# Ranking and edge programs of a two-layer graph kernel: GpSimd's loops written out, index columns read from the resident tile

## The chip, the cores and the metric

The kernel runs on one core of one Trainium2 chip (trn2). The metric is device time in microseconds (us), as the median of three runs. Engines are named as the profile names them: PE (TensorE, with PEld for its weight loads), DVE (VectorE), ACT (ScalarE), POOL (GpSimd) and SP (SyncE). GpSimd issues every indirect DMA of this kernel; SyncE issues the plain ones.

## What is computed

There are N = 50000 nodes with 256 features and E = 25000 edges (src random, dst sorted). The reference, cut to what matters:

```python
def gt_layer(edge_index, embeds, q, k, v, ln_s, ln_b):          # twice
    rows, cols = edge_index
    att = exp(clip(einsum((embeds[rows] @ q), (embeds[cols] @ k)), -10, 10))   # 8 heads
    norm = segment_sum(att, rows)[rows]
    agg = segment_sum(att / (norm + 1e-8) * (embeds[cols] @ v), rows)
    return layernorm(agg + embeds) * ln_s + ln_b

h = relu(layernorm(x))
x = x + (gt_layer(gt_layer(h @ W_P + W_P_b + W_pos)) @ inv_w + inv_b)
h = relu(layernorm(x))
H = h / |h|;  z_local = segment_sum((H @ W_gcn)[src] * dinv[src] * dinv[dst], dst) + b_gcn
out = x + l2norm(relu(z_local + beta / n * H @ (H.T @ H) @ W_V))   # edges and self loops
```

## The kernel before

The program is a chain of stages, with a barrier of all engines behind each (`phase_sems`).

- `rank_edges` sorts the edges by src. VectorE and TensorE work out, for 128 x 4 edges a step, where in the sorted list each edge belongs (`pos`, L499); GpSimd scatters the pairs (src, dst) there, four indirect DMAs a step, 49 steps (L400). A second pass over dst runs only if dst is unsorted, and here it is skipped.
- `dense_embed` works out what a node without edges gets in both layers; `unpack_lists` turns the sorted lists into the resident tiles `keyI`, `otherI` and `finI` (128 partitions x 2 lists x 196 columns, int32), one column for each group of 128 edges.
- `edge_attention` runs twice, once for each layer. One step handles ET = 4 groups of 128 edges, and there are EG = 49 steps. GpSimd gathers four tiles of source rows (`src_rows`, L1280) and four destination tiles (`dst_rows`, L1280), in layer 2 also four tiles of `x` (`x_rows<-in_x_dram`, L1280), and scatters the finished rows of the step SC = 7 (layer 2: 9) steps earlier (L1320). TensorE turns the rows, multiplies and sums over equal keys; VectorE and ScalarE do the attention and the layer norm.
- `dense_gcn` and `edge_gcn` do the same for the last stage: `g_src_rows` and `g_dst_rows` (L1887), results to `out_dram` (L1915), SC = 8.

What sets the order is the text of each engine's program. `run_steps` writes the first LO and the last steps out and puts the middle (steps 13 to 44, in `edge_gcn` 12 to 43) into a hardware loop with eight steps in its body. Because the step number is a register in the loop, GpSimd cannot name a column of `keyI` in the transfer itself. It first copies the step's four columns into a small tile with a fixed slot (`gather_idx`, L1296 and L1297; `final_idx`, L1315; `scatter_idx` and `scatter_pairs`, L396 and L397; in `edge_gcn` L1899, L1900 and L1911), waits for its own copies, and then issues the transfers from there. The slots are used again, so it also waits for the transfers that read them:

```python
pool.tensor_copy(idx[:, m % 8, 0, :], c["keyI"][:, 0, bass.ds(s * ET, ET)])                          # L1296
pool.tensor_copy(idx[:, m % 8, 1, :], c["otherI"][:, 0, bass.ds(s * ET, ET)]).then_inc(idx_ready, 1)  # L1297
pace(pool, pool_passed, idx_ready, s + 1)
pace(pool, pool_passed, emb_ready, s - 7)
gather(rrow, m % 8, table, 0, m % 8, r_loaded)
pace(pool, pool_passed, c_turned, s - 1)
gather(crow, m % 2, table, 1, m % 8, c_loaded)
```

`pace` is a wait followed by a semaphore increment. Four waits tie GpSimd to the rest: `emb_ready` (the source tiles are eight deep), `c_turned` (the destination tiles are two deep; TensorE must have turned step s - 2), `x2_ready` (layer 2, the x tiles) and `new_ready` (the rows to be scattered are done). In `edge_gcn` these are `hs_ready` and `o_ready`.

## Time and profile before

| | us |
|---|---|
| median of three runs (5108.89, 5113.4, 5114.1) | 5113.4 |
| span of the profiled execution (no other time of it is given) | 5107.2 |
| busy PE / PEld | 4068.1 (80%) / 3059.4 (60%) |
| busy DVE | 3742.1 (73%) |
| busy POOL | 2873.5 (56%) |
| busy ACT | 2796.6 (55%) |
| ranking, from the first scatter to the last | 220.5 to 522.3 |
| first attention layer, from the first gather to the last scatter | 1712.0 to 2585.1 |
| second attention layer | 2597.5 to 3730.7 |
| last edge stage | 4238.8 to 5096.1 |

The profile's span runs from the first to the last instruction; the runs' times also hold what lies around it, so the median is 6.2 us above the span. A busy time is the sum over instructions of one engine. For GpSimd the issue of an indirect DMA counts as busy; the pauses between two issues do not, and there are 2156 issues. A released wait is put down to what came last. The granted clock is TensorE's share of full speed.

### The profile page before, as it was taken

Reading aid. Unit: us, or ns where it says so; the run is one execution under the profiler, and the core shown is the slowest. Engines: PE = TensorE matmul, PEld = TensorE weight load, DVE = VectorE, ACT = ScalarE, POOL = GpSimd, SP = SyncE. Lnnn points to the kernel's source line nnn. Section 1 sums busy time; section 2 is a strip of 40 time slices with the busy share of each in tenths; the row PEclk is TensorE's granted clock in tenths of the full one; section 3 lists DMA queues with packets and bytes.
Section 4 is the critical chain, followed back from the end, with each engine's and each line's share of the span. In section 5 each row is a group of like instructions: output and inputs, shape, how many; then the busy total and the mean of one; then the engine's idle time right before and its main releaser. Section 6 shows DMA issues by size and latency. Waiting matters only on the chain. (4 is left out here: it accounts for less than half of the span.)

```text
span 5107.2 us, 82410 instructions
## 1 busy us (share of the span) xinstructions
PE 4068.1 (80%) x18257; PEld 3059.4 (60%) x18257; DVE 3742.1 (73%) x13690; ACT 2796.6 (55%) x7488; POOL 2873.5 (56%) x4025
## 2 busy tenths in 40 slices
PE   7885477778777677667649988998889997988887
PEld 2464366677666555555536666666567774666665
DVE  7996599999999566556636766766569995766665
ACT  0253477777777444434424544554479995545443
POOL 0277455555555577777667777777510005777775
PEclk9998799999999766666667887888799997998988
DMA  1132543344433222222222222222246664333332
GB/s 29 33 99 67 96 143 137 138 142 142 138 137 134 83 57 60 58 57 57 52 59 80 78 80 78 79 79 81 61 154 215 215 217 122 88 97 100 101 103 74
DMA packets 273086, 513.31 MB, mean 101 GB/s; under 512 B 88750, under 2 KB 128986, under 8 KB 272826
## 3 DMA queue, kind: packets, MB, share of 16 engines
q1 hardware_dynamic: 188154, 329.63, 20.3%
q0 software_dynamic: 84672, 181.14, 13.0%
q14 instruction: 209, 1.71, 0.1%
q8 instruction: 51, 0.84, 0.1%
HBM read 303.09 MB, written 223.76 MB: 103 GB/s over the span
## 5 line engine op out<-in xcount | busy, mean ns | idle before, releaser
L1280 POOL DMA_INDIRECT src_rows<-embed,gather_idx x392 | 402.0, 1025 | 184.0 <-issue 116.8
L1497 ACT COPY carry<-ps_a 32x136 f32<-32x136 f32 x392 | 103.6, 264 | 672.7 <-PE ps_a L1588 665.6
L1280 POOL DMA_INDIRECT dst_rows<-embed,gather_idx x392 | 376.4, 960 | 119.5 <-issue 119.5
L1083 PE MATMUL ps_x<-w2c,e1T 128*128 128x256 f32 (+1 forms) x782 | 226.0, 431 | 237.2 <-DVE x L917 236.6
L1046 PE MATMUL ps_hth<-r,rw 128*128 128x256 f32 x1564 | 376.7, 393 | 0.6 <-ACT rw L979 0.6
L1797 PE MATMUL n_ps_z<-n_wsum,n_hT 128*128 128x256 f32 x1564 | 359.3, 380 | 0.0
L1046 PEld LDWEIGHTS ps_hth<-r,rw 128*128 128x128 f32 x1564 | 313.6, 201 | 48.8 <-ACT rw L979 1.4
L1586 PE MATMUL ps_a<-vals,same_src 128*128 128x136 f32 x784 | 237.7, 396 | 104.7 <-ACT carry L1497 61.7
L1083 PEld LDWEIGHTS ps_x<-w2c,e1T 128*128 128x128 f32 (+1 forms) x782 | 152.5, 209 | 280.8 <-issue 258.3
L1797 PEld LDWEIGHTS n_ps_z<-n_wsum,n_hT 128*128 128x128 f32 x1564 | 287.4, 190 | 33.6 <-DVE n_hT L1718 0.3
L1628 PE MATMUL ps_kv<-qkv,cT 128*128 128x256 f32 x784 | 284.6, 528 | 15.0 <-DVE vals L1403 7.7
L1899 POOL COPY g_gather_idx<-keyI 128x4 int32 (+1 forms) x49 | 10.4, 213 | 507.0 <-POOLq L70 507.0
L1586 PEld LDWEIGHTS ps_a<-vals,same_src 128*128 128x128 f32 x784 | 172.3, 256 | 172.7 <-ACT carry L1497 110.8
L816 POOL COPY x<-k 128x3 f32<-128x3 f32 x131 | 24.7, 189 | 435.8 <-DVE k L902 435.8
L1320 POOL DMA_INDIRECT x_rows<-x_new,final_idx x196 | 196.2, 1001 | 127.9 <-issue 44.5
L1588 PE MATMUL ps_a<-carry,carry_to 32*128 32x136 f32 x780 | 259.5, 423 | 0.0
L1320 POOL DMA_INDIRECT embed<-e_new,final_idx x196 | 196.5, 1002 | 103.3 <-issue 44.9
L1915 POOL DMA_INDIRECT out_dram<-g_o_sb,g_final_idx x196 | 196.2, 1001 | 101.9 <-issue 44.8
L806 POOL TENSOR_TENSOR xt<-xt,bias 128x768 f32<-128x768 f32 x131 | 235.8, 1800 | 29.6 <-ACT h L999 29.6
L1377 DVE COPY cT<-ps_c 128x512 f32<-128x512 f32 x98 | 67.4, 688 | 248.7 <-PE ps_c L1573 248.4
L1573 PE MATMUL ps_c<-ident,dst_rows 128*128 128x128 f32 x392 | 81.0, 343 | 211.3 <-DMA dst_rows<-embed,gather_idx 211.3
L1628 PEld LDWEIGHTS ps_kv<-qkv,cT 128*128 128x128 f32 x784 | 213.0, 286 | 58.7 <-issue 19.1
(258 smaller groups left out, 12879.5 us busy)
## 6 DMA issues: line engine op xcount, KB each, us to landing
embed<-e SPq DMA_DIRECT2D x260, 198.0 KB, 2.8
x_rows<-x SPq DMA_DIRECT2D x130, 396.0 KB, 2.9
n_x_in<-x_rows SPq DMA_DIRECT2D x130, 396.0 KB
xt<-in_x_dram SPq DMA_DIRECT2D x130, 384.0 KB
out_dram<-n_o_sb SPq DMA_DIRECT2D x130, 384.0 KB
keys<-sorted_key_rows SPq DMA_DIRECT2D x98, 256.0 KB, 3.5
krow<-key_rows SPq DMA_DIRECT2D x49, 256.0 KB, 3.2
hrow<-key_rows SPq DMA_DIRECT2D x49, 256.0 KB, 3.5
```

What stands on the lines that cost most here:

```text
L806: pool.tensor_tensor(xs, xs, spread(c["bias2"], p, n, W), ALU.add).then_inc(xb_ready, 1)
L1046: o = pe.matmul(ps_hth[:, h, :], rw[0:p, mg % 2, j, h * P:(h + 1) * P], r[0:p, mg % 4, j, :], start=isinstance(g, int) and g == 0 and j == ...
L1083: o = pe.matmul(ps_x[0:p, j, :], e1T[:, mg % 2, j, 0:p], c["w2c"][:, :], start=True, stop=True)
L1280: pool.indirect_dma_start(tile[:, slot, j, :], None, source[:, :], bass.IndirectOffsetOnAxis(idx[:, islot, kind, j:j + 1], 0)).then_inc(lo ...
L1320: pool.indirect_dma_start(t["X2" if last else "E1"][:, :], bass.IndirectOffsetOnAxis(fidx[:, mg % 4, j:j + 1], 0), new, None, bounds_check ...
L1497: nc.scalar.copy(carry[QUAD:, j, :], ps_a[QUAD:, j, 0:VW]).then_inc(carry_ready, 1)
L1573: o = pe.transpose(ps_c[:, j, :], crow[:, mg % 2, j, 0:D], c["ident"][:, :])
L1586: o = pe.matmul(ps_a[:, j, 0:VW], S[:, p2, j, :], vals[:, p2, j, :], start=True, stop=first)
L1588: o = pe.matmul(ps_a[:, j, 0:VW], cm[QUAD:, p2, j, :], carry[QUAD:, (j - 1) % ET, :], start=False, stop=True)
L1628: o = pe.matmul(ps_kv[:, j, :, :], cT[:, j, :], wt[:, 1:3, :], start=True, stop=True)
L1797: o = pe.matmul(ps_z[0:p, mg % 2, k, :], hT[:, mg % 2, k, i, 0:p], wsum[:, i, :], start=i == 0, stop=i == 1)
L1915: pool.indirect_dma_start(t["out"][:, :], bass.IndirectOffsetOnAxis(fidx[:, mg % 4, j:j + 1], 0), o_sb[:, mg % 4, j, :], None, bounds_chec ...
```

## The change

All changes are in GpSimd's three programs, and one type. The loops and the copies go. Each indirect DMA names its index column in the resident tile, and the step number is a number when the program is written.

```diff
-        pos = sb("pos", [P, 2 * NT])
+        pos = sb("pos", [P, 2 * NT], I32)
...
-            def step(b, m, l):
-                slot = m % 2
-                if not isinstance(b, int) or b >= 2:
-                    pool.wait_ge(pair_stored[slot], dma_count(b - 2, slot, 2, 16 * ET))
-                    pool.sem_inc(pool_passed, 1)
-                pace(pool, pool_passed, pos_ready, b + 1)
-                pool.tensor_copy(idx[:, slot, :], pos[:, bass.ds(b * ET, ET)])
-                pool.tensor_copy(pay[:, slot, :, :], pairs[:, bass.ds((b - l * EG) * ET, ET), :]).then_inc(idx_ready, 1)
-                pace(pool, pool_passed, idx_ready, b + 1)
...
+            def scatter(l):
+                for b in range(l * EG, (l + 1) * EG):
+                    pool.wait_ge(pos_ready, b + 1)
+                    for j in range(ET):
+                        at = b * ET + j
+                        pool.indirect_dma_start(t["SORTED"][:, :], bass.IndirectOffsetOnAxis(pos[:, at:at + 1], 0),
+                                                pairs[:, at - l * NT, :], None).then_inc(pair_stored[b % 2], 16)
...
-            def step(s, m):
+            for s in range(STEPS):
                 if exists(s):
-                    if not isinstance(s, int) or s >= 8:
-                        if last:
-                            pool.wait_ge(x_loaded[m % 4], dma_count(s - 8, m % 4, 4, 16 * ET))
-                            pool.sem_inc(pool_passed, 1)
-                        pool.wait_ge(r_loaded[m % 8], dma_count(s - 8, m % 8, 8, 16 * ET))
-                        pool.sem_inc(pool_passed, 1)
-                    if not isinstance(s, int) or s >= 2:
-                        pool.wait_ge(c_loaded[m % 2], dma_count(s - 2, m % 2, 2, 16 * ET))
-                        pool.sem_inc(pool_passed, 1)
-                    pool.tensor_copy(idx[:, m % 8, 0, :], c["keyI"][:, 0, bass.ds(s * ET, ET)])
-                    pool.tensor_copy(idx[:, m % 8, 1, :], c["otherI"][:, 0, bass.ds(s * ET, ET)]).then_inc(idx_ready, 1)
-                    pace(pool, pool_passed, idx_ready, s + 1)
-                    pace(pool, pool_passed, emb_ready, s - 7)
-                    gather(rrow, m % 8, table, 0, m % 8, r_loaded)
-                    pace(pool, pool_passed, c_turned, s - 1)
-                    gather(crow, m % 2, table, 1, m % 8, c_loaded)
+                    need(pool, emb_ready, s - 7)
+                    gather(rrow, s % 8, table, c["keyI"], s, r_loaded)
+                    need(pool, c_turned, s - 1)
+                    gather(crow, s % 2, table, c["otherI"], s, c_loaded)
...
-                    if not isinstance(g, int) or g >= 4:
-                        pool.wait_ge(new_stored[mg % 4], dma_count(g - 4, mg % 4, 4, 16 * ET))
-                        pool.sem_inc(pool_passed, 1)
-                    pool.tensor_copy(fidx[:, mg % 4, :], c["finI"][:, 0, bass.ds(g * ET, ET)]).then_inc(fidx_ready, 1)
-                    pace(pool, pool_passed, fidx_ready, g + 1)
-                    pace(pool, pool_passed, new_ready, g + 1)
+                    pool.wait_ge(new_ready, g + 1)
```

`edge_gcn` is changed in the same way. The other engines' programs are the same.

Here is GpSimd's program in the ranking, the first body step of the loop before. The names in brackets are semaphores that it waits for; `ISA` and `REGISTER_ALU` work out addresses.

```order
L54 REGISTER_ALU [waits pair_stored1]
L396 ISA [waits pos_ready]
L396 COPY scatter_idx<-pos 128x4
L397 ISA
L397 COPY scatter_pairs<-pairs 128x8
L400 DMA sorted_pairs<-scatter_pairs,scatter_idx 50432x2 [waits scatter_idx_ready]
L400 DMA sorted_pairs<-scatter_pairs,scatter_idx 50432x2 x3
```

And two steps of it now:

```order
L390 DMA sorted_pairs<-pairs,pos 50432x2 [waits pos_ready]
L390 DMA sorted_pairs<-pairs,pos 50432x2 x3
L390 DMA sorted_pairs<-pairs,pos 50432x2 [waits pos_ready]
L390 DMA sorted_pairs<-pairs,pos 50432x2 x3
```

Both copies, the wait for them and the wait for the stored pairs are gone; the wait for the positions stays.

The second place is GpSimd in the second attention layer, one step in the loop before. Semaphores are used again from stage to stage, and the rows show the name of a semaphore's first use, so a name there says no more than that there is a wait.

```order
L1296 ISA [waits aux_ready,ones_set,onehot_used]
L1296 COPY gather_idx<-keyI 128x4
L1297 REGISTER_ALU
L1297 COPY gather_idx<-otherI 128x4
L54 REGISTER_ALU
L1280 DMA src_rows<-embed,gather_idx 128x132 [waits sel_ready,x2_ready]
L1280 DMA src_rows<-embed,gather_idx 128x132 x3
L1280 DMA dst_rows<-embed,gather_idx 128x132 [waits pairs_by_row_ready]
L1280 DMA dst_rows<-embed,gather_idx 128x132 x3
L1280 DMA x_rows<-in_x_dram,gather_idx 128x256 [waits b_ready,aux_ready]
L1280 DMA x_rows<-in_x_dram,gather_idx 128x256 x3
L1315 ISA [waits base_ready]
```

And one step now:

```order
L1269 DMA src_rows<-embed,keyI 128x132 [waits e1T_ready]
L1269 DMA src_rows<-embed,keyI 128x132 x3
L1269 DMA dst_rows<-embed,otherI 128x132 [waits seen_ready]
L1269 DMA dst_rows<-embed,otherI 128x132 x3
L1269 DMA x_rows<-in_x_dram,keyI 128x256 [waits w_ready]
L1269 DMA x_rows<-in_x_dram,keyI 128x256 x3
L1289 DMA x_rows<-x_new,finI 50000x264 [waits nmax_ready]
L1289 DMA x_rows<-x_new,finI 50000x264 x3
```

The sixteen transfers and the four waits on other engines' work are in the same order; nothing stands between them any more.

## Rows read from the trace of the kernel before

**Rows 1.** The page: its head.

```profile
span 5107.2 us, 82410 instructions
```

**Rows 2.** Stretches of four stages: us; PE, PEld, DVE, ACT, POOL busy; clock; DMA.

```profile
222.00:522.30 300.30, 211.03 (x1125) 171.86 (x1122) 238.20 (x1170) 139.12 (x230) 215.32 (x291) 0.92 0.29 81
1801.00:2524.00 723.00, 506.30 (x1646) 376.39 (x1644) 435.95 (x1317) 294.25 (x617) 519.75 (x614) 0.63 0.23 58
2757.30:3615.10 857.80, 775.24 (x2966) 541.33 (x2965) 581.35 (x1986) 428.33 (x1091) 618.02 (x726) 0.82 0.29 79
4338.00:5032.00 694.00, 630.27 (x2637) 452.15 (x2635) 460.89 (x1076) 351.05 (x902) 494.25 (x599) 0.91 0.34 98
```

**Rows 3.** Timeline of POOL, first attention layer: start, us, instruction, idle before.

```profile
1999.32 0.98 POOL L1320 DMA_INDIRECT embed<-e_new,final_idx  x1 [0.30 <-issue]
2000.28 0.22 POOL L1296 COPY gather_idx<-keyI 128x4 int32 x1
2000.40 0.29 POOL L1297 COPY gather_idx<-otherI 128x4 int32 x1
2001.64 1.01 POOL L1280 DMA_INDIRECT src_rows<-embed,gather_idx  x1 [0.95 <-POOL gather_idx L1297]
...
2011.01 0.95 POOL L1280 DMA_INDIRECT dst_rows<-embed,gather_idx  x1 [0.30 <-issue]
2011.97 0.20 POOL L1315 COPY final_idx<-finI 128x4 int32 x1
2013.13 1.03 POOL L1320 DMA_INDIRECT embed<-e_new,final_idx  x1 [0.96 <-POOL final_idx L1315]
```

**Rows 4.** Waits, first attention layer, 1950 to 2350: us, times, longest.

```profile
PE ps_c L1573 <- DMA dst_rows<-embed,gather_idx: 94.4, 23, 4.5
```

**Rows 5.** Timelines, end of the ranking: last positions, last scatter.

```profile
475.69 0.16 DVE L499 TENSOR_TENSOR pos<-sel,dup 128x4 f32<-128x4 f32 x1
521.34 0.97 POOL L400 DMA_INDIRECT sorted_pairs<-scatter_pairs,scatter_idx  x1 [0.30 <-issue]
```

**Rows 6.** Groups by line, POOL, ranking: count, busy, mean ns, idle.

```profile
L400 POOL DMA_INDIRECT sorted_pairs<-scatter_pairs,scatter_idx x196 | 196.1, 1000 | 85.9 <-issue 44.5 <-POOL scatter_pairs L397 39.3 <-DVE pos L499 1.2
```

**Rows 7.** Groups by line, POOL, second attention layer, 2592 to 3735 us.

```profile
L1320 POOL DMA_INDIRECT x_rows<-x_new,final_idx x196 | 196.2, 1001 | 127.9 <-issue 44.5 <-DVE x_new L1455 42.5 <-POOL final_idx L1315 40.6
L1280 POOL DMA_INDIRECT src_rows<-embed,gather_idx x196 | 193.8, 989 | 93.1 <-issue 68.4 <-POOL gather_idx L1297 22.8 <-DVE emb L1418 1.3
L1280 POOL DMA_INDIRECT x_rows<-in_x_dram,gather_idx x196 | 189.1, 965 | 59.7 <-issue 59.7
L1280 POOL DMA_INDIRECT dst_rows<-embed,gather_idx x196 | 187.7, 958 | 59.8 <-issue 59.8
```

**Rows 8.** Busy time by stretch, three single steps of the second attention layer.

```profile
2757.30:2775.00 17.70, 16.38 (x78) 11.64 (x77) 14.60 (x48) 9.96 (x25) 12.73 (x16) 1.00 0.30 86
2775.00:2798.10 23.10, 20.92 (x77) 14.55 (x76) 15.58 (x55) 12.01 (x31) 16.60 (x21) 0.78 0.27 75
2979.80:3013.20 33.40, 28.86 (x77) 19.05 (x76) 15.46 (x55) 12.11 (x31) 24.02 (x30) 0.59 0.30 81
```

**Rows 9.** Waits, second attention layer, 2850 to 3500 us.

```profile
PE ps_c L1573 <- DMA dst_rows<-embed,gather_idx: 12.3, 5, 4.1
```

**Rows 10.** Instructions on x_new: ns min/median/max, first and last start.

```profile
L1320 POOL DMA_INDIRECT x_rows<-x_new,final_idx x196: 978/987/1242, 2737.8 to 3729.7; - x196
L1455 DVE TENSOR_TENSOR x_new<-x_new x49: 157/159/185, 2726.0 to 3723.6; 128x4 f32<-128x4 f32 x49
```

**Rows 11.** Waits, last edge stage, 4350 to 4950 us.

```profile
ACT g_hs L2007 <- DMA g_src_rows<-x_rows,g_gather_idx: 152.2, 30, 7.0
```

**Rows 12.** Timelines of ACT and POOL, start of the last edge stage.

```profile
4307.68 2.08 ACT L2007 ACTIVATE g_hs<-g_src_rows 128x256 f32<-128x256 f32 x4
4321.41 2.06 ACT L2007 ACTIVATE g_hs<-g_src_rows 128x256 f32<-128x256 f32 x4
4327.25 1.21 POOL L1887 DMA_INDIRECT g_src_rows<-x_rows,g_gather_idx  x1 [0.91 <-POOL g_gather_idx L1900]
```

More of the change, by code:

```diff
@@ L406, in _ @@
             with if_unsorted(pool):
-                rank_steps(pool, step, 1)
+                scatter(1)
                 for i in range(2):
@@ L1318, in step @@
                     for j in range(ET):
[L1319 removed]
+                        at = g * ET + j
+                        new = x2[:, g % 4, j, :] if last else e1[:, g % 4, j, :]
                         pool.indirect_dma_start(t["X2" if last else "E1"][:, :],
[L1321 to L1322 removed]
@@ L1324, in _ @@
-            run_steps(pool, step, STEPS, LO, HI, UN)
+                                                bass.IndirectOffsetOnAxis(c["finI"][:, 0, at:at + 1], 0), new, None,
+                                                bounds_check=bound, oob_is_err=False).then_inc(new_stored[g % 4], 16)
             for k in range(4):
```

89 lines of the change are left out of this document (30 added, 59 removed).

## The prediction

> **What bounds the kernel now.** I read the page's head for the span, 5107.2 us [rows 1], then busy time by stretch for the four stages in which GpSimd issues indirect DMAs [rows 2]. There no engine is at 100%: in the first attention layer GpSimd shows 519.75 busy us of 723.00. That looks like slack and is none. In the timeline of GpSimd [rows 3] one transfer ends at 2000.30 and the next begins at 2001.64, with two copies between that end by 2000.69; each further transfer follows its forerunner by 0.30 us, and there are 12 of them in a step. The engine's pauses belong to its own chain: 1.34 us around the gather copies and 1.16 us around the final copy (2011.96 to 2013.13). A consumer confirms it: in 400 us TensorE waits 94.4 us for destination rows, 23 times, once a step [rows 4]. So GpSimd is the bound of that layer, and a wait of 4.1 us a step on TensorE shows that the others could run a step in 17.6 - 4.1 = 13.5 us, where 17.6 is 723.0 us over the 41 steps of the stretch. In the last edge stage ScalarE waits 152.2 us of 600 for gathered rows, 30 times [rows 11]: the same picture. In the ranking the last positions are done at 475.85, and the last scatter ends at 522.31 [rows 5]: GpSimd runs 46 us behind. The second attention layer is different: in 650 us TensorE waits only 5 times for destination rows, 12.3 us in all [rows 9], and is busy 775.24 of 857.80 us at a clock of 0.82 [rows 2]. There two bounds lie close together.
>
> **The change, part by part.** What it removes behaves alike in three stages: both pauses shrink to the 0.30 us of two transfers without a copy between. That a satisfied wait ahead of a transfer costs no more than this I take from the destination gathers: the first of each four stands behind a wait on TensorE's turning, and still all 196 of them have 59.8 us of pauses in sum, 0.305 each [rows 7]. So a full step loses (1.34 - 0.30) + (1.16 - 0.30) = 1.90 us, and a step that only gathers loses 1.04. The removed waits for landed and stored transfers were satisfied long before and cost nothing by themselves; they go with the copies.
>
> *Ranking.* GpSimd needs 4 x (1.000 + 0.30) = 5.2 us a step without copies [rows 6]. VectorE's 49 steps end at 475.85 [rows 5]; from about 220 on that is 5.2 to 5.4 us a step, so GpSimd keeps up and VectorE becomes the bound. The last scatter then begins some 0.9 us behind the last positions (0.95 is the pause from a released wait to a transfer in [rows 3]) and takes 5.1: it ends at 481.9 in place of 522.3. Gain 40 us, and no more unless VectorE gets faster. That VectorE now writes `pos` as int32 has no row; the instruction takes 0.16 us [rows 5], and half or double of that, 49 times, is -4 to +8 us. I take 0, since its size stays 128 x 4.
>
> *First attention layer.* 41 full steps x 1.90 and 7 that only gather x 1.04: 78 + 7 = 85 us. A step goes to 15.7 us, still above the 13.5 of the others. The tail behind the last gather is set by the others and stays.
>
> *Second attention layer.* GpSimd's own step is the sum of four means [rows 7]: 4 x (1.001 + 0.989 + 0.965 + 0.958) + 16 x 0.305 = 20.5 us without copies. The others, when rows are there in time, alternate between steps of 17.70 us at a clock of 1.00 and steps of 23.10 us at 0.78 [rows 8], 20.4 us in the mean. The 39 steps of the stretch took 857.80 us [rows 2], 22.0 each, because six of them took 28 to 33 us: the one shown took 33.40 at a clock of 0.59 [rows 8], and it begins where the rows gathered ahead are used up. With GpSimd at 20.5 in place of 22.4 this store is no longer eaten up, and such steps should not occur: 39 x 20.45 = 798, a gain of 60. In the filling before it I take 4 us, between 0 and 9 steps x 1.04. Together 64. Its bounds: GpSimd alone would give 39 x 1.90 + 9 x 1.04 = 83; if half of the slow steps stay, about 30.
>
> Here a page speaks of the same mechanism. The Trainium skill, TensorE: Matmul & The Clock Gate, section "HAM oscillation", says that waits for DMA between bursts of matmuls lower the clock, so that each next burst starts cold. The slow steps agree with it. The steps of 23.10 us do not quite: they have no wait for a DMA, and the clock is 0.78. If the rule were the whole story, steps with rows in time would all be like the 17.70, GpSimd's 20.5 would be the bound, and the layer would gain 83.
>
> *Last edge stage.* 40 full steps (694.0 us, 17.35 each) x 1.90 and 8 x 1.04 give 84 us. At its start the change runs into a new wait. The gather of step 8 begins at 4327.25 and needs ScalarE's step 6, done at 4323.47 [rows 12]; eight steps that are 1.04 shorter bring GpSimd there 8 us earlier, 4.5 too early. ScalarE's step 6 itself moves up a little, so I take off 4: gain 80. Afterwards GpSimd needs 15.45 us, and the others ran 4307.68 to 4321.41, 13.7 us a step, when rows were there [rows 12].
>
> *New waits on GpSimd.* Behind each of its four waits stand all its later transfers. The nearest one is in layer 2: the first finished rows are ready at 2726.1 and are scattered from 2737.8, 11.7 us later [rows 10]. Nine shorter steps plus one copy take 10.3 of it. It stays just open; if it closes, GpSimd waits for VectorE, which at that point is the bound anyway, and 0.9 us is added to a step that nobody waits for.
>
> *Cost of the transfers themselves.* In the trace issues differ little: 978 to 1242 ns for the same form, median 987 [rows 10]. The Trainium skill, SBUF — State Buffer, section "SBUF: two separate sides", warns that VectorE in some modes locks GpSimd out while it writes descriptors. By that rule shorter steps, with the same VectorE work in them, could hold back more issues; if one more in ten of the 1960 issues of the edge stages took 1242 ns, 196 x 0.26 = 50 us of the gain would go. Nothing in the sum uses this.
>
> **Sum.** 40 + 85 + 64 + 80 = 269 us. Span 5107.2 - 269 = 4838; the median stands 6 us higher: 5113.4 - 269 = 4844, and I say 4845.
>
> **Rivals.**
>
> *The second layer does not follow* (and some of the last stage). There TensorE is busy for 630.27 of 694.00 us at a clock of 0.91 [rows 2]; at 15.45 us a step the 13.7 leave 1.7 for cold stretches, and a starved step costs more than that. If layer 2 gives 30, the last stage 60, the first layer 78 and the ranking 36: 204 us, 4909. For it: the clock is measured, its cause is not. Against it: GpSimd runs two steps ahead, so single slow steps are caught up.
>
> *The pause is not the copy's.* If it came from the wait and not from the copy, only the copies' 0.3 to 0.2 us would go: about 0.5 us a step, 147 steps, 74 us, and 25 in the ranking: 5015. Against it speak the 0.305 us behind a wait [rows 7].
>
> *Slower: the index column costs more where it lies now.* One mechanism: each issue reads 128 indices, one a partition, and the resident tile is wider. No row has it. If every issue took the longest of its form, 1.24 in place of 0.98 us, the 2156 issues would cost 560 us, all on the bound: 5113.4 - 269 + 560 = 5404. It turns the sign from 269 / 2156 = 0.125 us an issue. Against it: the small tile that is read now is also a wider tile of which each issue reads one column.
>
> *Better.* If layer 2 becomes GpSimd's and the start of the last stage costs nothing: 40 + 85 + 83 + 84 = 292, 4821.
>
> **How the numbers follow.** Forecast, 4825 to 4875: 0.6. Better, below 4825: 0.08. Second layer does not follow, 4875 to 4940: 0.2. Pause not the copy's, 4940 to 5100: 0.07. Slower: 0.04; no difference: 0.01. The range 4812 to 4915 holds the forecast with its unknown sizes, most of the better case and most of the first rival. About 0.2% (10 us) is what a measurement of this kernel can tell from none. Faster 0.95, same 0.01, slower 0.04.
>
> **What would show it.** In the changed profile no copies in the edge stages and every pause between two issues near 0.30 us; GpSimd's step at 15.7, 20.5 and 15.5 us; the last scatter of the ranking within 6 us of the last positions; in layer 2 alternating steps of 17.7 and 23.1 us, none above 28, a clock near 0.89. Wrong it would be if issues grew longer than 1.0 us in the mean, if pauses near 0.95 stayed behind waits, or if layer 2 kept its steps of 33 us.

## Result and the profile after

The changed kernel takes 4877.9 us in the median of four runs (4867.7 to 4886.8), the kernel before beside it 5111.2 us (four runs, 5099.7 to 5114.1). The ratio is 0.9552 [0.9534, 0.957]: 233 us faster. That lies inside the predicted range and 33 us above the predicted 4845. The profiled execution took 4886.83 us itself, the longest of the four, so the spans of the two profiled executions lie 222 us apart and not 233.

The page, its head and its busy line:

```profile
span 4885.0 us, 79660 instructions
PE 4008.8 (82%) x18257; PEld 3023.2 (62%) x18257; DVE 3743.3 (77%) x13690; ACT 2796.7 (57%) x7488; POOL 2761.4 (57%) x3486
```

Each stage measured in both traces in the same way, from GpSimd's first indirect DMA to the end of its last:

| stage | before, us | after, us | change | forecast |
|---|---|---|---|---|
| ranking, end of the last scatter | 522.3 | 483.7 | -38.6 | -40 |
| first attention layer | 1712.0 to 2585.1 | 1672.0 to 2453.2 | -91.9 | -85 |
| second attention layer | 2597.5 to 3730.7 | 2465.2 to 3587.1 | -11.3 | -64 |
| last edge stage | 4238.8 to 5096.1 | 4096.0 to 4873.9 | -79.4 | -80 |
| between second layer and last stage | 508.1 | 508.8 | +0.7 | 0 |

Three terms out of four came as worked out, and one is missing almost whole. First the ones that came. GpSimd's timeline in the first attention layer (start, us, instruction, idle before) stands against [rows 3]: the step goes from gather to final scatter and on to the next gather with 0.30 us between issues and no 1.34 or 1.16 us anywhere.

```profile
1956.89 1.02 POOL L1289 DMA_INDIRECT embed<-e_new,finI  x1 [0.30 <-issue]
...
1962.09 0.99 POOL L1269 DMA_INDIRECT src_rows<-embed,keyI  x1 [0.30 <-issue]
```

TensorE still waits there for destination rows at every step (the waits, 1850 to 2250, to be held against [rows 4]: 94.4 us, 23 times), now 2.7 us each time in place of 4.1. GpSimd still is the bound, only a nearer one:

```profile
PE ps_c L1541 <- DMA dst_rows<-embed,otherI: 66.3, 25, 4.5
```

The end of the ranking, timelines of VectorE and GpSimd and GpSimd's group, against [rows 5, 6]. The last positions are done at 474.60 and the last scatter ends at 483.66. The pauses are now for `pos`: VectorE is the bound, though GpSimd is a step behind it at the very end.

```profile
474.44 0.16 DVE L489 TENSOR_TENSOR pos<-sel,dup 128x4 int32<-128x4 f32 x1
482.70 0.96 POOL L390 DMA_INDIRECT sorted_pairs<-pairs,pos  x1 [0.31 <-issue]
L390 POOL DMA_INDIRECT sorted_pairs<-pairs,pos x196 | 203.0, 1036 | 258.8 <-DVE pos L489 196.9 <-issue 61.9
```

Now the second attention layer. GpSimd's groups by line, 2460 to 3592 us, against [rows 7]:

```profile
L1289 POOL DMA_INDIRECT x_rows<-x_new,finI x196 | 195.6, 998 | 181.0 <-DVE x_new L1423 129.5 <-issue 51.5
L1269 POOL DMA_INDIRECT src_rows<-embed,keyI x196 | 187.8, 958 | 71.3 <-issue 59.4 <-POOLq L70 11.9
L1269 POOL DMA_INDIRECT dst_rows<-embed,otherI x196 | 187.1, 955 | 63.8 <-issue 57.9 <-PE ps_c L1541 5.9
L1269 POOL DMA_INDIRECT x_rows<-in_x_dram,keyI x196 | 186.8, 953 | 60.4 <-issue 59.4 <-DVE x_new L1437 1.0
```

The pauses behind copies are gone from here too, but in their place GpSimd waits 129.5 us for VectorE's finished rows, some 50 of it before its last gather of source and destination rows and the rest behind that. It would need (195.6 + 187.8 + 187.1 + 186.8) / 49 + 16 x 0.305 = 20.3 us a step; the 39 steps behind the filling took 21.7 each (22.0 before). Busy time by stretch (us; PE, PEld, DVE, ACT, POOL busy; clock; DMA share; GB/s) of the four edge stages, against [rows 2], and of two single steps, against [rows 8]:

```profile
222.00:484.00 262.00, 209.93 (x1118) 170.65 (x1116) 236.92 (x1166) 138.72 (x229) 200.39 (x194) 0.98 0.30 93
1764.00:2400.00 636.00, 486.15 (x1636) 364.49 (x1636) 426.24 (x1310) 291.65 (x612) 487.37 (x489) 0.64 0.24 66
2640.00:3460.00 820.00, 747.10 (x2865) 520.76 (x2863) 564.63 (x1918) 414.45 (x1053) 577.36 (x598) 0.82 0.28 81
4100.00:4750.00 650.00, 604.26 (x2661) 436.06 (x2662) 471.43 (x1103) 361.55 (x918) 490.95 (x502) 0.94 0.38 111
```

```profile
2982.30:3001.20 18.90, 16.45 (x78) 11.65 (x77) 15.31 (x51) 10.77 (x28) 14.38 (x15) 1.00 0.31 88
...
3030.20:3063.20 33.00, 28.72 (x78) 19.04 (x77) 15.82 (x55) 12.05 (x31) 16.07 (x17) 0.59 0.20 57
```

The clock of the layer is 0.82 as before, and steps of 33 us are still there. But they no longer begin with missing rows. TensorE's timeline at the start of the last of them:

```profile
3030.65 0.60 PE L1541 MATMUL ps_c<-ident,dst_rows 128*128 128x128 f32 x4
3034.75 0.49 PE L1554 MATMUL ps_a<-vals,same_src 128*128 128x136 f32 x2 [3.50 <-DVE avg L1330]
...
3035.74 2.08 PE L1563 MATMUL ps_hth<-r,rw 128*128 128x256 f32 x4
```

The destination rows are turned at once; the last gather of them had been issued 40 us earlier. What TensorE waits for, 3.50 us, is VectorE's `avg` (L1330). Behind it four `ps_hth` products take 2.08 us; in a step at full clock they take 1.13. Not all five long steps of this layer are of this kind. Those that start at 3001.6 and 3274.7 take 29.1 us, and TensorE waits 1.41 us for `avg` in each, as long as in the steps of 23.2 us; what makes these two long is not shown. TensorE's waits in both kernels tell the same, over 840 us of the kernel before (2760 to 3600, first two lines) and 820 us of the changed one (2640 to 3460, third line), of the layer each:

```profile
PE ps_a L1586 <- DVE avg L1362: 27.4, 20, 3.3
PE ps_c L1573 <- DMA dst_rows<-embed,gather_idx: 17.3, 7, 4.1
...
PE ps_a L1554 <- DVE avg L1330: 37.9, 29, 4.0
```

The wait for rows is gone, and the wait for `avg` has grown from 27.4 to 37.9 us. (Part of this difference is not the change: the first two experiments keep the copies in this layer and have no wait for rows in such a stretch either.) There is one `ps_a` tile, and TensorE may write the sums of the next step into it only when VectorE has made the averages of the last one from it. VectorE comes to that behind `x_new` and its statistics, for which it needs TensorE's x2 products, ScalarE's `std` and its own `rstd`. So TensorE's start of a step hangs on VectorE's answer to TensorE's end of the step before: a loop of the two in which GpSimd has no part. VectorE's timeline into that step holds a second thing:

```profile
3029.72 0.38 DVE L1305 BATCH_NORM_AGGREGATE mv<-st 128x2 f32<-128x6 f32 x4 [0.16 <-DVE st L1300]
3032.97 0.20 DVE L1317 RECIPROCAL rstd<-std 128x8 f32<-128x8 f32 x1 [2.87 <-issue]
```

VectorE stands 2.87 us in front of `rstd`, put down to "issue": nothing that the profile shows. ScalarE had finished `std` at 3030.62. In the other steps `rstd` follows `std` by 0.03 us (once by 0.21). It happens at 2849.5, 3033.0 and 3206.6, eight steps apart, and `rstd` is the first instruction of a step in VectorE's loop, whose body holds eight steps. I came to this reading only behind the eighth experiment.

### The profile page after: what moved, and what is told of

It reads as the page before. It is cut to its first block and busy times, and to the rows that moved or that the text cites. A ratio compares the mean times of both kernels' runs of the same rounds, so it can differ in the third digit from the quotient of the medians.

```text
span 4885.0 us, 79660 instructions
## 1 busy us (share of the span) xinstructions
PE 4008.8 (82%) x18257; PEld 3023.2 (62%) x18257; DVE 3743.3 (77%) x13690; ACT 2796.7 (57%) x7488; POOL 2761.4 (57%) x3486
## 5 line engine op out<-in xcount | busy, mean ns | idle before, releaser
L1854 POOL DMA_INDIRECT g_src_rows<-x_rows,otherI x196 | 189.2, 965 | 574.5 <-POOLq L70 508.8
L1269 POOL DMA_INDIRECT src_rows<-embed,keyI x392 | 380.4, 970 | 146.6 <-issue 134.7
L1269 POOL DMA_INDIRECT dst_rows<-embed,otherI x392 | 383.7, 979 | 123.5 <-issue 117.6
L1465 ACT COPY carry<-ps_a 32x136 f32<-32x136 f32 x392 | 103.9, 265 | 575.2 <-PE ps_a L1556 568.3
L1036 PE MATMUL ps_hth<-r,rw 128*128 128x256 f32 x1564 | 381.0, 396 | 0.6 <-ACT rw L969 0.6
L390 POOL DMA_INDIRECT sorted_pairs<-pairs,pos x196 | 203.0, 1036 | 258.8 <-DVE pos L489 196.9
L1289 POOL DMA_INDIRECT x_rows<-x_new,finI x196 | 195.6, 998 | 181.0 <-DVE x_new L1423 129.5
L1554 PEld LDWEIGHTS ps_a<-vals,same_src 128*128 128x128 f32 x784 | 164.8, 245 | 186.8 <-ACT carry L1465 109.6
L431 DVE TENSOR_SCALAR onehot<-iota_digit,ke 128x256 bf16<-128x256 bf16 x1176 | 242.2, 288 | 9.2 <-issue 7.9
L1563 PE MATMUL ps_hth<-r,rw 128*128 128x256 f32 x784 | 245.2, 445 | 3.2 <-DVE rw L1426 3.2
L1596 PEld LDWEIGHTS ps_kv<-qkv,cT 128*128 128x128 f32 x784 | 212.3, 285 | 57.0 <-issue 17.6
L1869 POOL DMA_INDIRECT out_dram<-g_o_sb,finI x196 | 198.8, 1014 | 76.8 <-issue 57.9
```

The lines of the kernel that those rows point to most:

```text
L431: o = dve.tensor_scalar(oh[:, j, d, :], iota[:, :], ke[:, 1 + d, l, bass.ds(tile, 1)], None, ALU.is_equal)
L1036: o = pe.matmul(ps_hth[:, h, :], rw[0:p, mg % 2, j, h * P:(h + 1) * P], r[0:p, mg % 4, j, :], start=isinstance(g, int) and g == 0 and j == ...
L1269: pool.indirect_dma_start(tile[:, slot, j, :], None, source[:, :], bass.IndirectOffsetOnAxis(index[:, 0, at:at + 1], 0)).then_inc(loaded[s ...
L1554: o = pe.matmul(ps_a[:, j, 0:VW], S[:, p2, j, :], vals[:, p2, j, :], start=True, stop=first)
L1563: o = pe.matmul(ps_hth[:, h, :], rw[:, mg % 2, j, h * P:(h + 1) * P], r[:, mg % 2, j, :], start=isinstance(g, int) and g == 0 and j == 0 a ...
L1596: o = pe.matmul(ps_kv[:, j, :, :], cT[:, j, :], wt[:, 1:3, :], start=True, stop=True)
```

## Experiments

**One: the second layer's program put back.** The changed kernel, but GpSimd's program of the second attention layer is that of the kernel before, loop, copies and waits.

```diff
+            if last:
+                def step(s, m):
+                    if exists(s):
...
+                        pool.tensor_copy(idx[:, m % 8, 0, :], c["keyI"][:, 0, bass.ds(s * ET, ET)])
+                        pool.tensor_copy(idx[:, m % 8, 1, :], c["otherI"][:, 0, bass.ds(s * ET, ET)]).then_inc(idx_ready, 1)
+                        pace(pool, pool_passed, idx_ready, s + 1)
...
+                run_steps(pool, step, STEPS, LO, HI, UN)
```

> The changed kernel, with GpSimd's program of the second attention layer as it was before (loop, copies, waits); the other three stages stay changed. Theory (from the two traces): the second layer gained only 11 us (1133 to 1122 us from its first gather to its last scatter), because TensorE and VectorE set its pace, so this kernel takes about 4878 + 11 = 4889 us and its second layer about 1133. Rival (the step of the prediction: GpSimd set the pace there, and the missing 50 us were lost in the other stages): about 4878 + 64 = 4942, with a layer of some 1186.

Measured: 4895.2 us (4892.3 to 4900.1), ratio 0.9573 [0.9557, 0.9589]; the layer is 1124.6 us long, 2.7 more than with the change. The medians of the whole kernels lie 17 us apart (the intervals of the two ratios overlap); either number is nowhere near 64, so the rival, at 4942, is out. But the theory's 1133 us for the layer missed too: most of the 11 us between the two kernels' layers does not come from GpSimd's program of this layer. TensorE's waits, 2640 to 3460, have no line for rows at all and this one for `avg`:

```profile
PE ps_a L1614 <- DVE avg L1390: 36.6, 25, 3.8
```

GpSimd makes 83.0 us of pauses behind copies in this layer, as before, and the layer hardly notices: TensorE's steps take 21.7 us, and each of the five longest (29 to 33 us) behind the filling begins with destination rows issued 4 us or more ahead. The store of rows gathered ahead (from the issue of a step's last destination gather to TensorE's turning of them) shrinks from 25 us at step 9 to 2 us at the last step, and lasts but for one wait of 2.6 us behind 3460.

**Two: written out, but with the copies.** The kernel before, its three loops written out, copies and waits kept. This splits "the loop" from "the copy".

```diff
-            run_steps(pool, step, STEPS, LO, HI, UN)
+            for s in range(STEPS):
+                step(s, s % UN)
```

> The kernel before with GpSimd's loops written out step by step and nothing else changed: the copies into small tiles, the waits for them and the waits for landed transfers all stay. Theory: the copies and the wait for them are the whole cost, so the time stays that of the kernel before, 5111 within 0.3%, with the pauses of 1.3 and 1.2 us a step still there. Rival: the loop with its address arithmetic is what cost, so this kernel gets most of the 233 us, near 4880; half and half would be near 5000.

Measured: 5117.0 us (5113.1 to 5123.2), ratio 1.001 [1.0, 1.0019]. The hardware loop costs nothing that shows. GpSimd's timeline in the first layer, where the step number now is a constant, shows the pause behind the copy as it was in [rows 3]:

```profile
1999.96 0.20 POOL L1317 COPY final_idx<-finI 128x4 int32<-128x4 int32 x1
2001.12 1.03 POOL L1322 DMA_INDIRECT embed<-e_new,final_idx  x1 [0.96 <-POOL final_idx L1317]
```

Its second layer, 1134.1 us long, has the copies too, and yet TensorE does not wait for rows once from 2762 to 3602; it waits 41.4 us for `avg`, 34 times, and six steps take 29 to 32 us. So the waits for rows in the kernel before (17.3 us) are no fixed mark of the copies: they come only where the rows gathered ahead run out.

**Three: the landed and stored waits put back.** The changed kernel with the removed waits on transfers in the three edge stages, without copies.

```diff
+                    if s >= 8:
+                        pool.wait_ge(r_loaded[s % 8], dma_count(s - 8, s % 8, 8, 16 * ET))
+                    if s >= 2:
+                        pool.wait_ge(c_loaded[s % 2], dma_count(s - 2, s % 2, 2, 16 * ET))
```

> The changed kernel with the waits for landed gathers and stored rows put back in the three edge stages, as constants (two or three a step ahead of the gathers, one ahead of the final scatters). Theory: they are satisfied long before, and a satisfied wait costs nothing at a transfer: 4878 within 0.3%, pauses of 0.30 us. Rival: several waits in a row hold up the issue, 0.1 to 0.5 us a step on 147 steps: 4893 to 4950.

Measured: 4873.3 us (4863.6 to 4891.3), ratio 0.9522 [0.9503, 0.9541], the same as the changed kernel. A wait on a semaphore that is already there costs nothing an issue would show: all pauses in the first layer stay at 0.30 us. With the second experiment this leaves the copy and the wait for it as the whole cause of the pauses; which of the two, no run tells apart.

**Four: TensorE's order turned round.** If the slow steps come from TensorE standing in front of `ps_a`, give it something to do there. The products `ps_hth` (L1563) of a step two back need nothing of the new step. In the changed kernel they stand behind `ps_a` in each of the four groups; here they stand ahead of it.

```diff
                 for j in range(ET):
+                    g, mg = s - T, m - T
+                    if last and exists(g):
+                        need(pe, rw_ready, g + 1)
+                        for h in range(2):
+                            o = pe.matmul(ps_hth[:, h, :], rw[:, mg % 2, j, h * P:(h + 1) * P], r[:, mg % 2, j, :],
...
                     g, mg = s - C, m - C
...
-                    g, mg = s - T, m - T
-                    if last and exists(g):
-                        need(pe, rw_ready, g + 1)
...
```

> The changed kernel; in the second attention layer TensorE does the product r x rw of each group of 128 edges ahead of the group's sums (ps_a) instead of behind them. Nothing is left out. Theory: in this layer the slow steps (29 to 33 us, clock 0.6) come from TensorE's own wait for VectorE's avg at the start of a step (1.4 us, at times 2.3 to 3.5), not from missing rows. The product needs nothing that is late and fills 1.1 us of that wait: the layer's steps go from 21.7 us towards GpSimd's floor of 20.3, the slow steps become rare, gain 20 to 50 us: 4830 to 4858. Rival A: the wait only moves behind the product and the sums come later by as much, so the loop TensorE to VectorE is as long as before: 4878 within 10, slow steps as many. Rival B: GpSimd is the bound: no change.

Measured: 4826.1 us (4813.2 to 4844.3), ratio 0.9444 [0.9415, 0.9474]: 52 us below the changed kernel, 2 more than the theory's upper end; both rivals are out. The layer is 1054.9 us long in place of 1121.9, its steps 20.2 us in place of 21.7, and the clock from 2640 to 3380 is 0.85. TensorE's waits for `avg` shrink from 37.9 us to (2640 to 3460, of which the last 50 us are the tail here; to 3380 it is 10.2):

```profile
PE ps_a L1564 <- DVE avg L1330: 14.7, 13, 4.0
```

20.2 us is as fast as GpSimd issues: by its groups of this run (196.2 + 190.2 + 188.2 + 185.8) / 49 + 16 x 0.305 = 20.4. Its lead over TensorE, 26 us at step 9, has shrunk to 19 at the last. The two bounds have met. One slow step is left, at 2837.5, and TensorE's timeline shows in it a wait that one product did not cover; VectorE's pause in front of `rstd`, 2.88 us, lies there:

```profile
2838.38 1.03 PE L1549 MATMUL ps_hth<-r,rw 128*128 128x256 f32 x4
2841.70 0.49 PE L1564 MATMUL ps_a<-vals,same_src 128*128 128x136 f32 x2 [2.29 <-DVE avg L1330]
```

**Five: the same order in the kernel before.** Is that just a second gain on top, or did it free the first one?

> The kernel before, with one edit: in the second attention layer TensorE does the product of the rw coefficients (ps_hth) ahead of the head of the next block (ps_a). Theory: in the kernel before, that layer's steps are held to about 22.4 us by GpSimd (20.3 us of issues and 2 us of pauses), so a TensorE that no longer waits for VectorE's averages gives little: the layer 1133 to 1110..1125 us, the total 5090 to 5110. Then the GpSimd change is worth 265 to 285 us beside this order of TensorE, where it was worth 233 without it. Rival: the reordering gives the 52 us it gave in the changed kernel here too, total about 5058; then the two changes only add up.

Measured: 5103.7 us (5101.6 to 5109.3), ratio 0.998 [0.9968, 0.9993]: about 10 us in place of 52. The layer goes from 1133.2 to 1127.2, 2 us above the theory's band. The first theory stands, and with this order of TensorE the change of GpSimd is worth 5103.7 - 4826.1 = 278 us, where it was 233. The waits of TensorE, 2760 to 3600, and the beginning of a step of 33.6 us (clock 0.59):

```profile
PE ps_c L1573 <- DMA dst_rows<-embed,gather_idx: 32.4, 17, 4.4
...
PE ps_a L1596 <- DVE avg L1362: 4.7, 5, 2.3
```

```profile
3202.62 0.66 PE L1573 MATMUL ps_c<-ident,dst_rows 128*128 128x128 f32 x4 [4.32 <-DMA dst_rows<-embed,gather_idx]
```

It is the mirror image of the changed kernel. There the wait for rows is gone and the wait for `avg` is longer; here the wait for `avg` is taken away (27.4 to 4.7) and the wait for rows grows (17.3 to 32.4). Either way slow steps stay: three of 33.5 to 33.7 us behind missing rows here, and one of some 30 with VectorE's pause in it. The four lengths of the layer:

| length of the second layer, us | order as it was | `ps_hth` first |
|---|---|---|
| GpSimd with copies | 1133.2 | 1127.2 |
| GpSimd without copies | 1121.9 | 1054.9 |

One alone gives 11 or 6 us, both together 78. Each length is that of one trace, and other traces with GpSimd's program of this layer unchanged differ by some us: 1134.1 (second experiment) and 1124.6 (first) with copies, 1124.4 (third, with waits that cost nothing) without. So of the numbers 11 and 6 only their smallness counts.

**Six: less work for TensorE.** The changed kernel without the one-row products that add the bias in the second layer's x2 (the bias is left out of that layer's output).

```diff
-                        pe.matmul(x2_out, c["ones"][0:1, :], c["bias2"][0:1, :], start=True, stop=False)
-                        o = pe.matmul(x2_out, n2T[:, j, :], c["w2"][:, :], start=False, stop=True)
+                        o = pe.matmul(x2_out, n2T[:, j, :], c["w2"][:, :], start=True, stop=True)
```

> The changed kernel without the one-row products that add the bias in the second layer's x2 (the bias is left out of that layer's output). Theory: the steps of 21.7 us are bound by the loop TensorE, VectorE and back, in which TensorE's time of a step lies, so taking TensorE work away shortens the layer by 20 to 60 us: 4820 to 4858. Rival: GpSimd or the gathered rows bound the layer, nothing changes: 4870 to 4885.

Measured: 4841.8 us (4828.8 to 4895.4), ratio 0.9498 [0.9435, 0.9561]. The median lies where the theory wanted it, but the runs scatter and the interval overlaps that of the changed kernel, so this supports and does not prove. The profiled run is the fastest of the four, and its layer is 1065.0 us long, 57 less: 19 in the steps up to step 9, 21 in the 39 steps behind them, 17 in the tail. In those 39 the gain is much smaller than the work taken away (2.5 us a step at full clock, four product pairs of 0.63 from start to start): they took 21.2 us each, only 0.5 less, because TensorE stands longer. Its waits, 2640 to 3400, and two steps:

```profile
PE ps_kv L1595 <- DVE x_new L1437: 65.2, 36, 3.0
PE ps_a L1554 <- DVE avg L1330: 46.8, 29, 3.9
```

```profile
3041.60:3065.80 24.20, 21.01 (x70) 15.89 (x69) 15.06 (x52) 11.05 (x28) 15.44 (x17) 0.65 0.27 74
3085.80:3102.50 16.70, 13.18 (x70) 10.81 (x69) 14.19 (x47) 9.96 (x25) 12.65 (x14) 0.99 0.31 85
```

The products that stay are done in 13.18 us at the full clock and need 21.01 at 0.65: most of what the lighter step gave, waits and clock took back.

**Seven: all `ps_hth` first.** One product covered the wait but once. Would four cover it always? Against the fourth experiment:

```diff
                 for j in range(ET):
                     g, mg = s - T, m - T
                     if last and exists(g):
                         need(pe, rw_ready, g + 1)
...
+                for j in range(ET):
                     g, mg = s - C, m - C
```

> The changed kernel, all four ps_hth products of a step ahead of its four ps_a products, where the run before this had them in alternation. Theory: the layer is then at GpSimd's 20.3 us per step and cannot gain more: 4815 to 4835, the same as with alternating products. Rival: the averages come even later than one product covers, and the last slow step goes: 10 us less, 4810 to 4818; or the sums of VectorE come later by four products and it loses 10 to 30.

Measured: 5016.4 us (5012.4 to 5018.5), ratio 0.9802 [0.9774, 0.9829]. Every expectation missed: 190 us slower than alternating products. TensorE's waits, 2640 to 3460, complete, have no `avg` in them, and none is longer than 0.9 us:

```profile
PE ps_a L1565 <- ACT carry L1465: 53.4, 99, 0.9
PE ps_kv L1582 <- DVE n2T L1381: 25.8, 33, 0.8
```

And yet a step takes 24.9 us, at a clock of 0.71. Within every step the clock goes to and fro, at the same place each time:

```profile
2801.30:2811.50 10.20, 8.58 (x45) 6.86 (x43) 7.62 (x25) 3.97 (x9) 7.04 (x9) 1.00 0.27 60
2811.50:2825.20 13.70, 12.92 (x32) 7.51 (x32) 6.50 (x25) 7.07 (x19) 7.64 (x8) 0.50 0.26 80
```

It falls in the last of the four `ps_a` groups, which now stand in a row, or right behind it. Three of them wait 0.35 to 0.91 us each for ScalarE's `carry` of the one before (L1465). The clock stays at half while the longest products run: x2's (L1582, L1583), which take 1.22 us a pair there and 0.70 at the full level. In the fourth experiment a `ps_hth` product stands between any two `ps_a` groups, in the time that ScalarE needs for `carry`. That this is what keeps the clock up is argued from the two traces, and no run shows it by itself. GpSimd waits 217.2 us of this layer for `x_new`; TensorE is the bound.

**Eight: alternating order and a cheaper bias.** The one-row fp32 product of the bias is split into two bf16 products, its upper and its lower part.

```diff
-                        pe.matmul(x2_out, c["ones"][0:1, :], c["bias2"][0:1, :], start=True, stop=False)
+                        pe.matmul(x2_out, ones_b[0:1, :], bias_hi[0:1, :], start=True, stop=False)
+                        pe.matmul(x2_out, ones_b[0:1, :], bias_lo[0:1, :], start=False, stop=False)
```

> The changed kernel with the ps_hth products first and the bias of the second layer added by two bf16 products of one row (its upper and lower part) in place of one in fp32. Theory: with the products reordered the body of the layer is at GpSimd's pace, so a lighter TensorE gains only in the filling and the tail of the layer: 0 to 15 us, 4811 to 4826. Rival: TensorE still sets the pace in part and it gains 20 to 40: 4785 to 4805.

Measured: 4799.9 us (4789.1 to 4808.0), ratio 0.938 [0.9349, 0.9411]. That is 78 us below the changed kernel; its size is the rival's (26 us below the fourth experiment), its place is the theory's. The layer is 23.9 us shorter than there: 7 in the steps up to step 9, 12 behind the last turned rows, and only 5 in the 39 steps between, which take 20.1 us. TensorE's waits from 2640 to 3380 show that GpSimd holds the layer again:

```profile
PE ps_c L1549 <- DMA dst_rows<-embed,otherI: 48.7, 26, 3.8
...
PE ps_a L1572 <- DVE avg L1333: 5.6, 9, 0.8
```

**Nine: VectorE's loop written out.** The changed kernel, TensorE's order as it was, with VectorE's loop of the attention layers written out.

```diff
-            run_steps(dve, step, END, LO, HI, UN)
+            for s in range(END):
+                step(s, s % UN)
```

> The changed kernel, with VectorE's loop over the steps of both attention layers written out as well (the order of TensorE is not touched). Read from the traces: at the first instruction behind each jump back of VectorE's loop (rstd, once in eight steps, three times a layer) VectorE stands 2.9 to 3.2 us although ScalarE's std was done 2.4 to 2.7 us before, TensorE then waits 3.3 to 4.0 us for avg, and three of the five long steps of the second layer are those. Theory: the pause is the jump; written out it goes, the three long steps with it, each worth 3 us of wait and some 8 to 10 us of products at the half level: the second layer is 25 to 40 us shorter, the first (held by GpSimd) 0 to 5, total 4835 to 4855. Rival: the pause has another cause, or VectorE's longer program costs the same in other places: 4870 to 4885.

Measured: 4851.9 us (4847.6 to 4862.7), ratio 0.9494 [0.9474, 0.9515]: 26 us below the changed kernel. The layer is 1087.0 us long in place of 1121.9, its steps 20.8 us. The theory stands. The line "rstd <- issue" is gone from VectorE's waits, the steps in which it fell take 23.1, 22.7 and 20.9 us, and TensorE's wait for `avg` never reaches 2 us (2640 to 3460):

```profile
PE ps_a L1560 <- DVE avg L1336: 28.2, 27, 1.4
```

Most steps now alternate between 17.6 to 18.4 us at a clock of 0.91 to 1.00 and 22.6 to 23.2 at 0.78, nearly as the prediction had it. Two of 29 us are left, with a wait of 1.4 us for `avg` and no pause of VectorE: the kind that stays unexplained.

**Ten: the same in the kernel before.**

> The kernel before, with VectorE's loop over the steps of both attention layers written out, GpSimd's loop and copies as they were. The long step at 2979.8 us that the prediction read as used-up rows has this pause of 3.18 us in it. Theory: as with the other order of TensorE, GpSimd's 22.4 us a step leave little to gain: 0 to 15 us, 5095 to 5113. Rival: the long steps of the kernel before were VectorE's jumps and not missing rows, and it gains 25 to 40 as in the changed kernel: 5070 to 5085.

Measured: 5117.0 us (5109.5 to 5122.4), ratio 1.0009 [0.9999, 1.0019]: no gain, 4 us above the theory's band. The layer is 1132.3 us long, 0.9 less. Two of the three steps that had VectorE's jump are short now (23.1 and 22.7 us), but there still are five of 30 to 33 us, and each begins with a wait of 3.5 to 4.4 us for destination rows. TensorE's waits, 2760 to 3600:

```profile
PE ps_c L1579 <- DMA dst_rows<-embed,gather_idx: 30.6, 11, 4.4
```

**Eleven and twelve: on top of the fastest.** Eleven is the eighth kernel with VectorE's loop of the attention layers written out, twelve has that of the last edge stage and of the embedding stage written out too (the same edit at `run_steps(dve, step, EG + O, ...)` and `run_steps(dve, step, STEPS - 1, ...)`).

> The run with the alternating order and the split bias (4799.9 us), with VectorE's loop of the attention layers written out. Theory: GpSimd holds the second layer at 20.1 us a step already, so the pauses are covered by its lead in part: 0 to 10 us, 4790 to 4800. Rival: the two or three long steps that are left (28.6 to 30.1 us) are what keeps the layer from GpSimd's pace in its tail, and it gains 10 to 25: 4775 to 4790.

> As the run before, with VectorE's loops of the last edge stage and of the embedding stage written out too. In the embedding stage VectorE is busy 929 of 970 us and stands 33.3 us behind 13 jumps back, 2.6 us each; it is the bound there. Theory: these 33 us go, the last edge stage gives nothing (GpSimd's): 4757 to 4770 if the run before is at 4795. Rival: a program of 112 steps written out (14 times as long) makes VectorE wait for its instructions, and it loses 10 to 50 us.

Measured: 4804.2 us (4797.6 to 4809.1), ratio 0.9398 [0.938, 0.9415], and 4761.2 us (4755.4 to 4764.8), ratio 0.9311 [0.9295, 0.9328]. Eleven gives nothing: the layer is 1032.2 us long, before 1031.0, since GpSimd holds it. Twelve gives 43 us, nearly all in the embedding stage, where VectorE is the bound: the first attention layer begins at 1636.9 in place of 1677.4. VectorE's waits in the embedding stage of the changed kernel had this line, and of twelve have none of its kind:

```profile
DVE st L834 <- issue: 33.3, 13, 2.9
```

At 4761.2 us this is the fastest version, 117 us below the changed kernel.

## Why the prediction was right, and where it failed

The total lies in the stated range, but only because the range took in part of the first rival: the forecast's own band, 4825 to 4875, was missed by 3 us. Three terms came by the mechanism that was given for them; the fourth is missing by 53 us. That the total is only 33 us off is in part luck: the first layer gave 7 us more than its term, and the profiled execution, in which the four terms come to 221 us of the 269, was the longest of its four, so that the medians show 233.

**The pause is the copy's: right.** The sum took (1.34 - 0.30) + (1.16 - 0.30) a step from [rows 3] and reasoned that a satisfied wait costs no more than 0.305. The second experiment (loop gone, pause still there) and the third (waits back, no pause) show it each from its side. The rival at 5015 is out.

**Ranking, 40: right.** It came to 38.6. The last scatter ends 9.1 us behind the last positions where 6.0 were said: GpSimd's issues took 1.036 us in the mean, not 1.000, and it was still a step behind when VectorE finished.

**First layer, 85: right, short by 7.** 78 + 7 came as said. The rest is in the issues: the 588 transfers took 0.996 us in the mean, before 1.009, 588 x 0.013 = 7.6 us. The text had put a bound of 50 us on the other side for this, after the Trainium skill, SBUF — State Buffer, section "SBUF: two separate sides", which warns that VectorE can lock GpSimd out while it writes descriptors. The traces show no such cost: shorter steps hold the same VectorE work, and the issues of both attention layers grew no longer (the second: 757.3 us for 784, before 766.8). Only the ranking's did, by 0.036 us, on 196.

**Last stage, 80: right.** 79.4, and the new wait at its start is where it was put: GpSimd's source gathers wait 6.8 us for ScalarE's `g_hs` there (groups by line, 4094 to 4874; the 508.8 are the time between the stages). The clock of the stage rose from 0.91 to 0.94.

```profile
L1854 POOL DMA_INDIRECT g_src_rows<-x_rows,otherI x196 | 189.2, 965 | 574.5 <-POOLq L70 508.8 <-issue 58.8 <-ACT g_hs L1960 6.8
```

**Slower by the index column: wrong, as thought.** No form of issue grew by the 0.125 us that would have turned the sign.

**The first finished rows of layer 2: stays open, right, by more than said.** They are ready at 2588.6 and scattered from 2596.0, 7.4 us later, where 11.7 - 10.3 = 1.4 was worked out: without copies TensorE and VectorE also got through the filling sooner.

**Second layer, 64: wrong, and this is the failed step.** The text read the slow steps as follows: the one shown "begins where the rows gathered ahead are used up. With GpSimd at 20.5 in place of 22.4 this store is no longer eaten up, and such steps should not occur". TensorE's timeline of that very step, which the text did not read, shows what it waited for:

```profile
2979.76 0.60 PE L1568 MATMUL ps_r<-ident,src_rows 128*128 128x128 f32 x4
2980.82 0.66 PE L1573 MATMUL ps_c<-ident,dst_rows 128*128 128x128 f32 x4 [0.45 <-DMA dst_rows<-embed,gather_idx]
2984.78 0.49 PE L1586 MATMUL ps_a<-vals,same_src 128*128 128x136 f32 x2 [3.30 <-DVE avg L1362]
```

0.45 us for rows, and 3.30 for `avg`. Of the other five long steps of the stretch four do begin with a wait for rows, of 1.9 to 4.1 us, and the fifth follows one of those and holds VectorE's next jump. The conclusion took one of two waits for the only one. In the terms of the sum, the mis-sized one is the pace of the others when rows are there: put at 20.4 us a step, it is 21.7 in the changed kernel, where the destination rows of every step from step 9 on were issued 29 us or more ahead. The row that it rested on [rows 9] tells of destination rows alone; the list of TensorE's waits in the same layer has 27.4 us for `avg`, 20 times, just above it. In these 3.30 us lies the pause of VectorE's loop: it stood 3.18 us in front of `rstd`, until 2982.97, and ScalarE's `std` had been done at 2980.31. The first experiment shows that GpSimd's pauses are worth next to nothing in the layer. The fourth and the ninth lessen the other wait, the one by covering it (37.9 to 14.7 us), the other by taking out the cause of its longest cases (none above 1.4 us), and the layer gives 67 and 35 us more. The fifth and the tenth show that this takes both: in the kernel before the same two edits are worth 6 and 1 us of the layer. With both bounds moved the gain, 78.3 us, is close to the 83 that the text gave as GpSimd's own bound.

So "the second layer does not follow", at 4909, was the case that came, in its range of 4875 to 4940, but stronger than it was drawn in the layer (11 in place of 30) and not at all in the other stages. It had named the clock. In the steps with a long wait most of the price is the clock's: the step of 33.0 us is 14.1 longer than one of 18.9 at full clock, and of that 12.3 is TensorE's busy time (28.72 against 16.45) at a clock of 0.59, and 1.8 its waits, since the shorter step waits 1.15 us for `avg` too. For the two steps of 29.1 us no long wait comes before the fall of the clock, and their cause stays open. "None above 28 us, a clock near 0.89" failed with the same step: five of the 39 took 29 to 33 us, at 0.82 in the mean.

**The sentence on the clock.** The prediction weighed the Trainium skill, TensorE: Matmul & The Clock Gate, section "HAM oscillation", by which waits for DMA between bursts of matmuls make each next burst start cold, at the lower clock. The fifth experiment's slow step, 4.32 us of wait for rows and 33.60 us at 0.59, agrees. The slow step that the prediction showed does not, as its wait for rows was 0.45 us. The changed kernel's, 3.50 us for VectorE and 33.00 us at 0.59, shows that the wait need not be one for DMA. The seventh fits least: 0.71 in the mean and no wait over 0.9 us.

**VectorE's loop, which the prediction did not see.** The profile of the changed kernel shows that VectorE stands 2.9 to 3.2 us at the first instruction of a loop's body, three times in the second attention layer, 2.4 us three times in the first, and thirteen times, 2.6 us each, in the embedding stage, and the ninth and twelfth experiment that the time goes with the loop. The Trainium skill, Runtime: NRT & Kernel Launch, section "Instruction fetch mechanics", says that a taken branch to a target outside the fetched pages stalls the engine until they are fetched. VectorE's trace agrees. GpSimd's does not show it: with its loop written out nothing changed (second experiment).

Open: what exactly in TensorE's work of the seventh experiment lets the clock fall, and what makes two of the five long steps of the changed kernel long. For the first the traces give the place, behind `ps_a` groups in a row, and not the rule. Nor was it tried why the pause behind a copy is 0.95 us where that between issues is 0.30.

## What to carry to other kernels

Before putting a price on a wait that goes, list every wait of the engine that paid for it, in the same stretch, and ask which comes next: where two engines can hold up a third at nearly the same pace, each change alone gives little, and the two belong together. An experiment that changes the order on the waiting engine, giving it work that needs nothing new ahead of its wait, tells cheaply which wait counts, and here it was itself worth 52 us. Idle time put down to "issue" that comes back every so many steps is worth a look at the loop: write out the loop of the engine that bounds the stage, and only of that one. Copying index columns just before an indirect DMA cost about 1 us of GpSimd's time for each copy-and-wait, most of it in the pauses, which count in no busy time.

## What the runs showed of the hardware that was not expected

- TensorE's clock can go to half in every step although TensorE never waits longer than 0.9 us: 10.2 us at 1.00 and 13.7 (in every third step 17.1) at 0.50 in turn, in the seventh experiment, where products with short waits stand in a row. The same products in alternation (fourth experiment) ran at 0.85 in the mean, and the kernel was 190 us faster.
- Less work on TensorE can be given back in part. Without the bias products the clock was 0.79 (2640 to 3400) and not 0.82 (2640 to 3460), and of the 2.5 us that went from each of the 39 steps only 0.5 was gained. The layer as a whole was 57 us shorter, most of it in its filling and its tail.
- A jump back costs VectorE 2.4 to 3.2 us, and GpSimd nothing that shows (5110.6 against 5117.0 us with its loops written out, an interval that just touches no difference). Where VectorE is the bound, 13 jumps were worth 40 us.
